# Fewer semaphore waits on TensorE, and no filler matmuls in the tail, in a token, sparse attention and ternary FFN kernel

### What is the reference?

```
# 1. tokens: mean of every 4 frames (63 tokens), 32 position features appended, linear
h = concat(mean4(x), fourier(pos)) @ W.T + b                       # (64, 63, 256)
# 2. attention on layernorm(h): 16 heads of 16 channels, top 6 of 63 keys kept
scores = (q @ k.T) * 0.25 ; keep top_k(scores, int(0.1 * 63)) ; softmax ; @ v
h = h + (attn @ w_out + b_out)
# 3. ternary feed forward on layernorm(h)
x_int = clip(round(ln(h) / scale), -127, 127)
h = h + (x_int * scale) @ (ternary - 1).T + bias
```

### Which lines change?

TensorE's waits are gathered in two helpers. `wait_last` takes all the steps of one engine that a TensorE step depends on, waits once for the last of them in that engine's order, and not at all where an earlier wait already covered it. `wait_once` waits for a load or a constant only at its first use. The other engines drop repeated waits on constants in the same way, and some pairs of waits change places; VectorE's first `oT` waits for all four `hb`, and its `xiT` waits for `h2b` where `y` did before. The five fillers in the tail of TensorE's list are gone; those of the start stay. Steps that no list names are added too (`open`, `minus`, `hbp`, and ScalarE's `h2` and `xiT`; GpSimd's `mask` is rewritten but in no list); of them only two memsets run, on GpSimd at the start.

```
 ORDERS["pe"]:
-        proj:3@5<pv:3 ff:0@7<xiT:0 fill:2@0 xiT:2@6<proj:1 fill:2@0 ff:2@7<ff:0 xiT:1@6<xiT:2 xiT:3@5<proj:3 fill:1@0 ff:1@7<ff:2
+        proj:3@5<pv:3 ff:0@7<xiT:0 xiT:2@6<proj:1 ff:2@7<ff:0 xiT:1@6<xiT:2 xiT:3@5<proj:3 ff:1@7<ff:2

+        def position(engine, step):
+            return [s[:3] for s in order(ORDERS[engine])].index(step)
+        def last(engine, *steps):
+            name, t, i = max(steps, key=lambda step: position(engine, step))
+            return done[engine][name], turn(engine, name, t, i)

 @block.tensor
-            def wait_read(step):
-                name, t, i = order(step)[0][:3]
-                ...
-                elif name == "qk":
-                    pe.wait_ge(q_done, turn("act", "q", t, i))
-                    pe.wait_ge(k_done, turn("act", "k", t, i))
-                elif name == "s":
-                    pe.wait_ge(z_done, turn("dve", "z", t, i))
-                    if masked_by(t, i) == "dve":
-                        pe.wait_ge(mask_done["dve"], turn("dve", "mask", t, i))
-                ...
+            def readers(engine, before):
+                ...                      # the steps of this engine that read the banks in before
+            ended = {"act": -1, "dve": -1}
+            def wait_last(engine, *steps):
+                at = max([position(engine, step) for step in steps], default=-1)
+                if at > ended[engine]:
+                    ended[engine] = at
+                    pe.wait_ge(*last(engine, *steps))
+            waited = []
+            def wait_once(signal, count):
+                if signal not in waited:
+                    waited.append(signal)
+                    pe.wait_ge(signal, count)

-            def scores(t, i):
-                for c in range(CH):
-                    pe.wait_ge(q_done, turn("act", "q", t, c))
-                    pe.wait_ge(k_done, turn("act", "k", t, c))
+            def scores(t, i, before):
+                before = before + held[t]
+                wait_last("act", ("q", t, 0), ("k", t, 0), ("q", t, 1), ("k", t, 1), *readers("act", before))
+                wait_last("dve", *readers("dve", before))
                 ...                      # and so for every other TensorE step

             for name, t, i, _, before in order(ORDERS["pe"]):
-                for other in before:
-                    wait_read(other)
-                steps[name](t, i)
+                steps[name](t, i, before)

 @block.vector
             def mask_top(t, i):
-                dve.wait_ge(pr_cleared, 1)
                 dve.wait_ge(top8_done, turn("dve", "max", t, i))
             def normalise_p(t, i):
+                dve.wait_ge(rden_done, turn("act", "rden", t))
                 dve.wait_ge(pv_ps, turn("pe", "pv", t))
-                dve.wait_ge(rden_done, turn("act", "rden", t))
+                if turn("dve", "oT", t) == 1:
+                    dve.wait_ge(hb_done, T)
             def attended(t, i):
-                dve.wait_ge(hb_done, turn("pool", "hb", t))
                 dve.wait_ge(ao_ps, turn("pe", "proj", t))
             def integers(t, i):
                 dve.wait_ge(xiT_ps, turn("pe", "xiT", t))
+                dve.wait_ge(h2b_done, turn("pool", "h2b", t))
             def finished(t, i):
-                dve.wait_ge(scale_done, 3)
-                dve.wait_ge(h2b_done, turn("pool", "h2b", t))
                 dve.wait_ge(ff_ps, turn("pe", "ff", t))
+                if does("act", "xiT", t):
+                    dve.wait_ge(h2b_done, turn("pool", "h2b", t))
+                if turn("dve", "y", t) == 1:
+                    dve.wait_ge(scale_done, 3)

 @block.gpsimd
             nc.gpsimd.memset(v[:, :, :, :, :, :], 0.0).then_inc(v_cleared, 1)
+            nc.gpsimd.memset(relu_bias[:, :], ACT_MAX - ROUND).then_inc(relu_bias_done, 1)
+            nc.gpsimd.memset(minus[:, :], -ACT_MAX).then_inc(minus_done, 1)
```

More of the change, by code:

```diff
@@ L154, in audio_tower @@
         gap = sb("gap", [P, T, PARTS, HPP, 1])
+        over = sb("over", [P, HPP, 64])
         pr = sb("pr", [P, T, PARTS, HPP, 64])
@@ L240, in audio_tower @@
         gap_done = sem("gap_done")
+        over_done = sem("over_done")
         z_done = sem("z_done")
@@ L252, in audio_tower @@
         h2_done = sem("h2_done")
+        h2_copied = sem("h2_copied")
+        opened = sem("opened")
+        residual_in = sem("residual_in")
+        relu_bias_done = sem("relu_bias_done")
+        minus_done = sem("minus_done")
+        xiT_done_act = sem("xiT_done_act")
         st2_done = sem("st2_done")
@@ L266, in keys, with does, in_opened_psum, h2_ready @@
             return a[:, t, i, :, 0:N]
+        def does(engine, name, t, i=0):
+            return (name, t, i) in [s[:3] for s in order(ORDERS[engine])]
+        def in_opened_psum(t):
+            return does("pe", "open", t)
+        def h2_ready(t):
+            if in_opened_psum(t):
+                return h2_copied, turn("act", "h2", t)
+            return h2_done, turn("dve", "h2", t)
+        def attended_in(t):
+            return in_psum("open", t)[:, 0:D] if in_opened_psum(t) else h2[:, t, :]
         def masked_by(t, i):
@@ L320, in residual_1 @@
             def residual_1(t, i):
-                pool.wait_ge(b_attn_done, 1)
                 pool.wait_ge(hx_done, turn("act", "hx", t))
+                if turn("pool", "hb", t) == 1:
+                    pool.wait_ge(b_attn_done, 1)
                 nc.gpsimd.tensor_tensor(hb[:, t, :], hx[:, t, :], b_attn[:, :], ALU.add).then_inc(hb_done, 1)
             def mask_top(t, i):
-                pool.wait_ge(pr_cleared, 1)
+                pool.wait_ge(z_done, turn("dve", "z", t, i))
                 pool.wait_ge(gap_done, turn("dve", "gap", t, i))
[L329 to L332, removed]
+                nc.gpsimd.tensor_tensor(over[:, :, 0:N], z[:, t, i, :, 0:N], gap[:, t, i, :, :].broadcast_to([P, HPP, N]),
+                                        ALU.subtract).then_inc(over_done, 1)
+                pool.wait_ge(over_done, turn("pool", "mask", t, i))
+                nc.gpsimd.tensor_scalar(keys(pr, t, i), over[:, :, 0:N], 0.0, None, ALU.is_ge)\
+                    .then_inc(mask_done["pool"], 1)
             def kept(t, i):
@@ L341, in residual_2 @@
             def residual_2(t, i):
-                pool.wait_ge(rows_in, 16)
-                pool.wait_ge(h2_done, turn("dve", "h2", t))
+                pool.wait_ge(*h2_ready(t))
+                if turn("pool", "h2b", t) == 1:
+                    pool.wait_ge(rows_in, 16)
                 nc.gpsimd.tensor_tensor(h2b[:, t, :], h2[:, t, :], b_ffn, ALU.add).then_inc(h2b_done, 1)
@@ L496, in top_scores @@
                     for g in range(HPP // RPP):
-                        last = nc.vector.max(out=top8[:, t, i, r * (HPP // RPP) + g, :], in_=keys_in_psum(t, i)[:, r, g, :])
-                last.then_inc(top8_done, 1)
+                        end = nc.vector.max(out=top8[:, t, i, r * (HPP // RPP) + g, :], in_=keys_in_psum(t, i)[:, r, g, :])
+                end.then_inc(top8_done, 1)
             def by_key(a, t, i):
@@ L537, in statistics_2 @@
             def statistics_2(t, i):
-                dve.wait_ge(h2_done, turn("dve", "h2", t))
-                nc.vector.bn_stats(out=st2[:, t, :], in_=h2[:, t, :]).then_inc(st2_done, 1)
+                if in_opened_psum(t):
+                    dve.wait_ge(ao_ps, turn("pe", "proj", t))
+                else:
+                    dve.wait_ge(h2_done, turn("dve", "h2", t))
+                nc.vector.bn_stats(out=st2[:, t, :], in_=attended_in(t)).then_inc(st2_done, 1)
             def moments_2(t, i):
@@ L577, in _, with keep_busy @@
         def _(pe):
-            def keep_busy(t, i):
+            def keep_busy(t, i, before):
                 for _ in range(WARM_UP):
@@ L622, in positions @@
-            def positions(t, i):
+            def readers(engine, before):
+                found = []
+                for name, t, i in [order(step)[0][:3] for step in before]:
+                    if engine == "act":
+                        found += {"warm": [("hx", t, 0)], "pos": [("pos", 0, 0)], "hnT": [("hnT", t, 0)],
+                                  "qk": [("q", t, i), ("k", t, i)], "v": [("v", t, 0)], "pT": [("pT", t, i)],
+                                  "dn": [("ln", t, 0)]}.get(name, [])
+                        if name == "xiT" and does("act", "xiT", t):
+                            found.append(("xiT", t, 0))
+                        if name == "proj" and in_opened_psum(t):
+                            found.append(("h2", t, 0))
+                    else:
+                        found += {"crow": [("crow", 0, 0)], "pv": [("oT", t, 0)], "ff": [("y", t, 0)]}.get(name, [])
+                        if name == "s":
+                            found.append(("z", t, i))
+                            if masked_by(t, i) == "dve":
+                                found.append(("mask", t, i))
+                        if name == "proj" and not in_opened_psum(t):
```

(127 more changed lines are left out.)

98 lines of the change are left out of this document (40 added, 58 removed).

### Where does the old version spend its time?

One profiled execution on the slowest core, in us unless ns is written; L12 is line 12 of the kernel. 1 busy time (PEld: TensorE's weight loads), 2 busy tenths in 40 slices (PEclk: granted clock), 3 DMA queues, 4 the chain that ended last, 5 costly groups with the idle time before them and its releaser, 6 DMA issues.

```text
span 54.6 us, 1538 instructions; the slowest of 8 cores (52.9 to 54.6 us)
## 1 busy us (share of the span) xinstructions
PE 46.8 (86%) x537; PEld 31.4 (57%) x538; DVE 38.3 (70%) x140; ACT 32.8 (60%) x90; POOL 21.9 (40%) x31
## 2 busy tenths in 40 slices
PE   3999999998999999849997997999999999468500
PEld 2343354683878687639884994685687667024100
DVE  2040013049907779999999799899999899999710
ACT  4500295034199739996999899998988671440000
POOL 5930005926208199581850493493001445500000
PEclk9999999999999999999999999999999999999998
DMA  0578999996873000000000000000000000002231
GB/s 0 175 88 251 193 273 407 374 273 164 318 290 119 0 12 0 0 0 0 12 12 0 0 0 0 0 12 0 0 0 0 12 0 0 0 0 96 96 126 66
DMA packets 2642, 4.59 MB, mean 84 GB/s; under 512 B 299, under 2 KB 844, under 8 KB 2636
## 3 DMA queue, kind: packets, MB, share of 16 engines
q1 hardware_dynamic: 2636, 4.51, 28.7%
HBM read 3.99 MB, written 0.52 MB: 83 GB/s over the span
## 4 chain that ended last, share of the span: by engine, by line
PE 50%; DVE 32%; issue 9%; ACT 2%; DVEq 1%; ACTq 0%
DVE top L497 8%; PE ps L656 7%; PE ps L580 7%; PE ps L631 6%; PE ps L587 6%; DVE pr L518 5%; PE ps L697 4%; PE ps L685 4%; PE ps L667 4%; PE ps L721 3%; DVE st L539 3%; DVE h L535 2%; PE ps L625 2%; DVE y L565 2%; DVE xiT L558 2%
## 5 line engine op out<-in xcount | busy, mean ns | idle before, releaser
L275 POOL TENSOR_TENSOR pr<-ex,pr 128x504 f32<-128x504 f32 x6 | 7.5, 1261 | 5.8 <-ACT ex L428 5.8
L497 DVE MAX8 top<-ps 128x8 f32<-128x63 f32 x64 | 8.9, 214 | 1.2 <-PE ps L685 1.1
L656 PE MATMUL ps<-hnT,wqk 128*128 128x128 f32 x64 | 8.3, 281 | 0.1
L656 PEld LDWEIGHTS ps<-hnT,wqk 128*128 128x128 f32 x64 | 7.5, 191 | 1.0 <-issue 1.0
L460 DVE TENSOR_REDUCE xsT<-X 128x128 f32<-128x512 f32 x4 | 2.7, 677 | 6.1 <-DMA X<-in_x 6.1
L315 POOL TENSOR_TENSOR X<-X 128x256 f32<-128x256 f32 x4 | 2.9, 725 | 9.6 <-DMA X<-in_x 9.6
L412 ACT ACTIVATE k<-ps,bk_par,tokc 128x128 f32<-128x128 f32 x16 | 6.5, 468 | 0.0
L587 PE MATMUL ps<-const-bfloat16-1.0 128*128 128x512 bf16 x15 | 5.9, 486 | 0.1
L344 POOL TENSOR_TENSOR h2b<-h,bias_rows 128x256 f32<-128x256 f32 x4 | 2.9, 723 | 7.6 <-DVE h L535 7.6
L505 DVE TENSOR_TENSOR z<-ps,top 128x504 f32<-128x504 f32 x8 | 5.4, 669 | 0.0
L631 PE MATMUL ps<-tokc,xsT 128*128 128x256 f32 x16 | 5.3, 418 | 0.0
(11 more groups left out here) (66 smaller groups left out, 78.1 us busy)
## 6 DMA issues: line engine op xcount, KB each, us to landing
X<-in_x SPq DMA_DIRECT2D x8, 256.0 KB, 7.0
wqk<-in_w_qk SPq DMA_DIRECT2D x1, 512.0 KB, 7.3
out<-y SPq DMA_DIRECT2D x4, 128.0 KB, 2.0
tokc<-in_w_tok SPq DMA_DIRECT2D x1, 260.5 KB, 5.6
wo<-in_w_out SPq DMA_DIRECT2D x1, 256.0 KB, 6.2
wv<-in_w_v SPq DMA_DIRECT2D x1, 256.0 KB, 9.6
bias_rows<-in_rows SPq DMA_DIRECT2D x1, 256.0 KB, 9.7
tern_i<-in_w_ffn SPq DMA_DIRECT2D x1, 256.0 KB, 9.7
```

Of the source, the lines that this page charges most:

```text
L275: eng.tensor_tensor(keys(pr, t, i), keys(ex, t, i), keys(pr, t, i), ALU.mult).then_inc(p_done[i][t], 1)
L497: last = nc.vector.max(out=top8[:, t, i, r * (HPP // RPP) + g, :], in_=keys_in_psum(t, i)[:, r, g, :])
L656: last = nc.tensor.matmul(chunks_in_psum("qk", t, c)[:, o, :], wqk[:, ci, at:at + P], hnT[:, t, ci, :], start=(ci == 0), stop=(ci == CH - 1))
```

### How long did it take before?

| | |
|---|---|
| time, three executions | 56.49, 56.5, 58.06 us; median 56.5 |
| the profiled execution's own time | 56.56 us |
| its span (slowest core) | 54.6 us |
| PE busy | 46.8 us (86%), 537 instructions |
| DVE busy | 38.3 us (70%), 140 instructions |
| ACT busy | 32.8 us (60%), 90 instructions |
| POOL busy | 21.9 us (40%), 31 instructions |
| chain that ended last, by engine | PE 50%, DVE 32%, issue 9%, ACT 2% |
| fillers (line 587) | 15 matmuls, 5.9 us busy |

### Faster or slower?

The kernel now needs 2.7% less time.

The kernel after takes 54.7 us (median of four runs, 54.59 to 54.9) against 56.89 us for the kernel before on the same chip (median of four, 56.49 to 58.06). The ratio is 0.9733 with a 95% interval of 0.9669 to 0.9796: faster by 2.0 to 3.3%, where 55.8 us against 56.5 us (a ratio of 0.988) was forecast. The ratio is taken over those executions in which neither die ran long at a lower clock, so it is not the quotient of the two medians.

A forecast was written before the change was run, and what follows sets the result against it. From about 20 us on VectorE was taken to set the pace, with TensorE mattering only at the scores of tiles 2 and 3. The sum was 56.5 - 0.58 - 0.10 = 55.8 us, between 55.2 and 56.5.

The forecast's parts named there:

- The idle times of 0.40 and 0.48 us before the scores: TensorE idle before the scores of tiles 2 and 3, read as satisfied waits passed singly; most of both should close.
- 0.32 + 0.26 = 0.58 us: VectorE's idle time for the scores of tiles 2 and 3, all of which it was to get back.
- nothing at tile 1: At the scores of tile 1 no gain was expected, because VectorE is full there.
- All other waits are worth 0.10 us: 0.05 us for TensorE in the first 20 us, perhaps 0.05 us for VectorE's own dropped waits.
- a tail in which VectorE is 97% busy: Tail: VectorE 97% busy and fillers in TensorE's waiting time, so taking the fillers out gives nothing.
- The fillers lie in idle time: Tail fillers run while TensorE waits anyway, one pair ending 0.27 us before the feed forward; removal gives nothing.
- a granted clock that halves: Tail without fillers at half clock: 1.9 us more, 57.8 us in all; slower by over 2% had chance 0.05.
- five at 0.38: Last chain at half clock: three feed forwards and two transposes, about 0.38 us more each, 1.9 us in all.
- a gain of over 2%: Whole kernel faster by over 2%: chance 0.17, against 0.78 for within 2%.

### Why was the prediction right in its direction and short in its size?

**The main cause** is that a wait which has long been satisfied still costs its engine time when it is tested behind the one that really holds the step up, and that one costs time itself when it does not stand on the working instruction. The compiled program puts the wait that is stated first on the working instruction itself and the others, up to two at a time, into extra instructions ahead of it; TensorE ran 85 such instructions, now it runs 26. With TensorE's waits alone changed, the distance from VectorE's first top-8 search to its last pair of results (read from the timelines, as the first search itself moves with the loads) fell from 31.74 to 31.07 us and the ratio was 0.9853 (0.9781 to 0.9926). With the waits of the other three engines alone changed it fell to 31.38 us (ratio 0.9839, 0.9702 to 0.9976). The whole change brought 30.58 us where the clock held: 0.67 + 0.36 = 1.03 us from the parts alone and about 0.1 us more that only appears when both are there. Part of that is visible: z of tile 3 (VectorE's shifted scores) starts 0.08 us earlier than with TensorE's waits alone changed, while the other engines' waits alone had not moved it.

**"The idle times of 0.40 and 0.48 us before the scores are the cost of passing satisfied waits one by one."** Right. With only the waits ahead of the scores gathered, both gaps vanished. With the binding wait in the first of four extra instructions the scores came 0.42 us after it, in the first of two 0.25 us (satisfied waits added to the kernel after), and with it on the scores' own instruction 0.05 us: 0.09 to 0.10 us for each extra instruction, whose own records start 0.11 us apart. Extra instructions ahead of the binding wait cost nothing (five of them: still 0.05 us).

**"VectorE gets back 0.32 + 0.26 = 0.58 us at the scores of tiles 2 and 3, and nothing at those of tile 1."** Too small at its place: with only the waits ahead of the scores gathered, VectorE reached tile 3's z 0.79 us earlier. The idle time of 0.26 us was worth 0.35 us, because VectorE's neighbours start before the recorded end of the one ahead (z and search of tile 3: 0.59 us from start to start after, 0.93 us before, for a z that is recorded as 0.67 us), and "nothing at tile 1" missed: the search of tile 1 had lost 0.11 us inside a group that the profile shows as one. But the end saw only 0.42 us of the 0.79, since VectorE then stood 0.47 us idle for ScalarE's reciprocal, which in the kernel before had ended at the same moment as VectorE's own work (41.13 and 41.12 us). So 0.58 us was too low at the scores and too high at the end, and that it lies between the two is luck.

**"All other waits are worth 0.10 us."** This is the term that was mis-sized, and it makes the miss. The waits ahead of the scores alone give 0.42 us at the end; the other TensorE waits give 0.25 us more (31.32 to 31.07), nearly all in the tail (from oT of tile 2, the scaled attention output, to the last results), and the waits of the other engines 0.36 us, of which 0.30 us in the tail. I took a tail in which VectorE is 97% busy for one in which waits could not count. But there each step of VectorE hands over to another engine and back, and extra wait instructions stand between these steps. A ScalarE step that follows VectorE's mv started 0.10 us after it before and 0.04 us after the change, a VectorE step behind a projection 0.11 and 0.04 us, a GpSimd step behind VectorE's h 0.14 and 0.08 us, TensorE's weight load behind xi 0.12 and 0.05 us. In all, the tail took 9.99 us before and 9.49 us after.

**"The fillers lie in idle time, so taking them out gives nothing; the risk is a granted clock that halves."** Right that nothing is gained: with only the fillers out, no step came earlier. The risk was real but far smaller than its price of 1.9 us: in the profiled execution of that kernel the clock fell to 1.2 GHz on all cores, the last pair came up to 0.5 us later, and the kernel was slower by 0.7% (0.2 to 1.2%). The fall comes so late that only the transposes of the last two tiles (together 1.04 us instead of 0.63) and their feed forwards (1.01 instead of 0.71) run at the lower level: four steps at 0.15 to 0.2 us more each, not five at 0.38. In the profiled execution of the kernel after three of eight cores show it, by 0.1 to 0.5 us; the mean clock of that execution was 0.980, and of the three others 0.962 to 0.967, so they probably lost more.

**The time.** 55.8 us was forecast, 55.2 at the lowest; 54.7 us was measured, and 0.9733 of the 56.5 us that the forecast started from is 55.0 us. So what the forecast had as unlikely came, a gain of over 2%, to which it had given a chance of 0.17. Of the 1.5 us between 56.5 and 55.0 us the distances explain about 1.15 us. The rest is open: the first search was 0.2 us earlier on the median core (18.26 against 18.45 us), but cores differ by 1.5 us there and the slowest core's was the same (19.47 and 19.49 us), so this is not put down to the change.

### What carries over to other kernels?

Count the waits that stand ahead of each step, and look in the compiled program at which one is tested last: the wait that really holds the step up belongs on the working instruction itself (here by stating it first), and constants and loads that were waited for once need no second wait. "Issue" idle time of an engine right behind the end of what it waited for is the sign to look for; 0.4 us of it here was four extra wait instructions. An engine that is 97% busy in a stretch can still gain from shorter hand-overs there, and a gain that is handed to it upstream lasts only as far as the next engine that was on time with it.

### What was not expected of the hardware?

- An extra wait instruction costs TensorE 0.09 to 0.10 us from the binding wait on, and nothing ahead of it (five of them: still 0.05 us). In the tail, one instruction fewer made the hand-overs to ScalarE, VectorE and GpSimd 0.06 to 0.07 us shorter.
- The distances between VectorE's steps repeat within 0.05 us over 30 us on nearly all cores whose clock holds, while the first search moves by 1.5 us between the cores of one run. Changes of 0.1 us, which timed runs with an interval of half a per cent or more can't show, can be read there.
- Five filler matmuls in the tail decide whether the clock holds: in the kernel before, the mean granted clock was 0.990 to 0.998 with them and 0.955 to 0.969 without.
